# First octets convolved in halves, x turned by DMA, last states turned two slots on

## The edit

Five things are done.

1. Octets 0 to 3 are convolved in halves of four graphs. Octets 0 and 1 go through before step 0, octets 2 and 3 inside steps 0 and 1. Octet 0's inputs are loaded in halves.
2. The normalised x is split into high and low halves of f16 in `nat`, before it is turned; a DMA turns this pair into `half`. GpSimd adds the two halves into h, and ScalarE scales h back. TensorE's turn of x and the second set of h are gone.
3. The last states are turned in slots 18, 19, 20, 21 of a round, counted from its start, where they were turned in 20 to 23.
4. The later octets' adjacencies are turned in slots 3, 7, 11, 15 of a round, where it was 4, 7, 10, 13.
5. `z_gate` and `n_gate` have two buffers.

```diff
     def adjT_slot(o):
-        return ROUND * (o // OCTETS - 1) + 4 + 3 * (o % OCTETS) if o >= OCTETS else o - 10
-    def x1T_slot(o):
-        return ROUND * (o // OCTETS) + o % OCTETS - 4
+        return ROUND * (o // OCTETS - 1) + 3 + 4 * (o % OCTETS) if o >= OCTETS else None
     def hT_slot(o):
-        return ROUND * (o // OCTETS + 1) + o % OCTETS
+        return ROUND * (o // OCTETS) + ROUND - 2 + o % OCTETS
# SyncE
+                s = n + 1
+                if is_first_layer(s):
+                    wait(sp, nat0_lo_done, quads(octet_of(s)))
+                    wait(sp, z_mm, s - OCTETS + 1)
+                    sp.dma_start_transpose(
+                        half[:, s % OCTETS, :, :].rearrange("p t (b c) -> p (t b) c", c=P),
+                        nat[:, s % 2, :, :].rearrange("p t c -> p (t c)")).then_inc(half0_in[s % 2], 16)
# TensorE
-                for o in in_slot(x1T_slot, n):
-                    wait(pe, x1_done, o + 1)
-                    free_tile("x1T", o)
-                    for b in range(BATCH):
-                        last = nc.tensor.transpose(ps_l[:, cols(b)], x1_of(o)[:, cols(b)], ident[:])
-                    last.then_inc(x1T_mm, 1)
+            turn_adj(0, HALVES)
+            turn_misc()
+            convolve(0, HALVES)
+            pe.wait_ge(misc_set, 1)
+            linear(0, HALVES)
+            turn_top()
+            turn_adj(1, HALVES)
+            turn_weights()
+            convolve(1, HALVES)
+            linear(1, HALVES)
+            pe.wait_ge(turned_set, 3)
+            aggregate(0)
+            message_weights()
+            turn_adj(2, HALVES)
...
                     product(ps_rz, w_msgs[0], msgs, False, True).then_inc(r_mm, 1)
+                    if n < 2:
+                        convolve(n + 2, HALVES)
                     wait(pe, cand_done, n)
                     product(ps_n, w_state[2], state, True, True).then_inc(hn_mm, 1)
+                    if n < 2:
+                        linear(n + 2, HALVES)
# ScalarE, in slot n
+            def first_hi(s, parts):
+                o = octet_of(s)
+                wait(act, agg_mm, s - 1)
+                if is_first_layer(s - 2):
+                    wait(act, half0_in[s % 2], 16 * turned_back(s - 2))
+                for b, e in parts:
+                    wait(act, x1_done, quads(o, e))
+                    nc.scalar.activation(nat[:, s % 2, 0, cols(b, e)], x1_of(o)[:, cols(b, e)], ACT.Copy,
+                                         scale=MESSAGE_SCALE).then_inc(nat0_hi_done, (e - b) // QUAD)
...
+                if is_first_layer(n):
+                    wait(act, h0_sum_done, octet_of(n) + 1)
+                    nc.scalar.activation(h_of(n), h_of(n), ACT.Copy, scale=1.0 / MESSAGE_SCALE).then_inc(h0_done, 1)
+                if n < 2:
+                    first_norm(n + 2)
+                if is_first_layer(n + 2):
+                    first_hi(n + 2, WHOLE)
# VectorE, in slot n
+                if is_first_layer(n + 1):
+                    first_lo(n + 1, WHOLE)      # the low half into nat
...
+                if n < 2:
+                    for b, e in HALVES:
+                        residual(n + 2, b, e)
+                        first_sum(n + 2, b, e)
...
+                if n < 2:
+                    for b, e in HALVES:
+                        first_statistics(n + 2, b, e)
# GpSimd, in slot n, ahead of the difference of step n - 1
+                if is_first_layer(n):
+                    pool.wait_ge(half0_in[n % 2], 16 * turned_back(n))
+                    wait(pool, hT_mm, octet_of(n) - OCTETS + 1)
+                    nc.gpsimd.tensor_tensor(h_of(n), half[:, n % OCTETS, 0, :], half[:, n % OCTETS, 1, :], ALU.add)\
+                        .then_inc(h0_sum_done, 1)
                     wait(pool, h_done, s)
+                    if is_first_layer(s):
+                        wait(pool, h0_done, octet_of(s) + 1)
-                    nc.gpsimd.tensor_tensor(diff[:], h_of(s), n_gate[:], ALU.subtract).then_inc(diff_done, 1)
+                    nc.gpsimd.tensor_tensor(diff[:], h_of(s), n_gate[:, s % 2, :], ALU.subtract).then_inc(diff_done, 1)
```

More of the change, by code:

```diff
@@ L73, in layer_of, with is_first_layer, is_later_layer, quads @@
         return n % ROUND // OCTETS
+    def is_first_layer(n):
+        return is_step(n) and layer_of(n) == 0
+    def is_later_layer(n):
+        return is_step(n) and layer_of(n) > 0
     def last_step(o):
         return ROUND * (o // OCTETS) + ROUND - OCTETS + o % OCTETS
+    def quads(o, e=BATCH):
+        return 2 * o + e // QUAD
+    def pairs(n):
+        return (ROUND - OCTETS) * (n // ROUND) + n % ROUND - OCTETS + 1
+    def turned_pairs(n):
+        return (ROUND - OCTETS) // 2 * (n // ROUND) + (n % ROUND - OCTETS) // 2 + 1
+    def turned_back(n):
+        return OCTETS // 2 * (n // ROUND) + n % ROUND // 2 + 1
+    LODGERS = [(part, o) for o in range(OCTETS) for part in ("adjT", "conv", "lin")]
+    for n in range(LAST_SLOT + 1):
+        LODGERS += [("hT", o) for o in hT_at(n)]
+        LODGERS += [("lin", o) for o in adjT_at(n - 2)]
+        LODGERS += [("conv", o) for o in adjT_at(n - 1)]
+        LODGERS += [("adjT", o) for o in adjT_at(n)]
     with ExitStack() as ctx:
@@ L203, in resnorm_graph_kernel @@
         x1_done = sem("x1_done")
-        x1T_mm = sem("x1T_mm")
+        nat0_hi_done = sem("nat0_hi_done")
+        nat0_lo_done = sem("nat0_lo_done")
+        half0_in = [sem(f"half0_in{i}") for i in range(2)]
+        h0_sum_done = sem("h0_sum_done")
         h0_done = sem("h0_done")
@@ L300, in _, with turn_misc, turn_top, turn_weights @@
         def _(pe):
[L301 to L307, removed]
+            def turn_misc():
+                pe.wait_ge(first_in, 16 * 4)
+                for i, a in enumerate((w0_in, mask_in, bias_in)):
+                    last = nc.tensor.transpose(ps_rz[:, cols(i)], a[:], ident[:])
+                last.then_inc(misc_turned, 1)
+            def turn_top():
                 pe.wait_ge(top_rows_set, 1)
                 nc.tensor.transpose(ps_agg[:, cols(0)], top_rows[:], ident[:]).then_inc(top_turned, 1)
+            def turn_weights():
                 pe.wait_ge(weights_scaled, 2 * GATES)
@@ L382, in _, with wait_tile, turn_adj @@
[L382 to L386, removed]
+            def wait_tile(part, o, e):
+                i = LODGERS.index((part, o))
+                if i > 0:
+                    part, o = LODGERS[i - 1]
+                    wait(pe, {"adjT": normT_done, "conv": convT_done, "lin": s0_done, "hT": w_done}[part], quads(o, e))
+            def turn_adj(o, parts):
+                for b, e in parts:
+                    wait_adj(pe, o, b, e)
+                    wait_tile("adjT", o, e)
+                    for i in range(b, e):
+                        last = nc.tensor.transpose(ps_l[:, cols(i)], adj_raw[:, o % RAW, cols(i)], ident[:])
+                    last.then_inc(adjT_mm, (e - b) // QUAD)
@@ new lines, in convolve @@
+            def convolve(o, parts):
+                for b, e in parts:
+                    wait(pe, xd_done, quads(o, e))
+                    wait(pe, normT_done, quads(o, e))
+                    wait_tile("conv", o, e)
+                    for i in range(b, e):
+                        last = nc.tensor.matmul(ps_l[:, cols(i)], xd[:, cols(i)], normT[:, cols(i)],
+                                                start=True, stop=True)
+                    last.then_inc(conv_mm, (e - b) // QUAD)
@@ new lines, in linear, with turn_state @@
+            def linear(o, parts):
+                for b, e in parts:
+                    wait(pe, convT_done, quads(o, e))
+                    wait_tile("lin", o, e)
+                    for i in range(b, e):
+                        last = nc.tensor.matmul(ps_l[:, cols(i)], convT[:, cols(i)], w0T, start=True, stop=True)
+                    last.then_inc(lin_mm, (e - b) // QUAD)
+            def turn_state(o):
+                wait(pe, h_done, last_step(o) + 1)
+                wait_tile("hT", o, BATCH)
+                for i in range(BATCH):
+                    last = nc.tensor.transpose(ps_l[:, cols(i)], h[:, o % OCTETS, cols(i)], ident[:])
+                last.then_inc(hT_mm, 1)
@@ new lines, in aggregate @@
+            def aggregate(s):
+                wait(pe, adj01_done, octet_of(s) + 1)
+                wait(pe, agg_lo_done, s)
+                if is_later_layer(s):
+                    pe.wait_ge(nat_in[s % 2], 16 * turned_pairs(s))
+                for b, e in HALVES:
+                    if is_first_layer(s):
+                        wait(pe, nat0_lo_done, quads(octet_of(s), e))
+                    for i in range(b, e):
+                        edges = adj01[:, s // ROUND % 2, s % OCTETS, cols(i)]
+                        nc.tensor.matmul(ps_agg[:, cols(i)], nat[:, s % 2, 1, cols(i)], edges, start=True, stop=False)
+                        last = nc.tensor.matmul(ps_agg[:, cols(i)], nat[:, s % 2, 0, cols(i)], edges,
```

(225 more changed lines are left out.)

356 lines of the change are left out of this document (147 added, 209 removed).

## What the kernel has to compute

```python
def conv(x, adj, alpha, W, b):                 # layer 0
    A = adj * alpha[0] + eye(128)
    d = A.sum(axis=2) ** -0.5
    h = einsum('bij,bjf->bif', d[:, :, None] * A * d[:, None, :], x)
    return relu(einsum('bnf,of->bno', h, W) + b)

def gru_net(x, adj, mask, weight, w_ih, w_hh, b_ih, b_hh):   # layer 1
    A, h = (adj != 0), x
    for l in range(5):
        m = einsum('bnd,de->bne', h, weight[l])
        agg = einsum('bij,bid->bjd', A, m)
        h = gru_cell(agg, h, w_ih, w_hh, b_ih, b_hh)   # gates r, z, n
    return h * mask[..., None]

x = layernorm(x + conv(x, adj, ...))
x = layernorm(x + gru_net(x, adj, nodemask, ...))
```

## Where the time went without the edit

| what | value |
|---|---|
| time, median of 3 | 931.2 us |
| profiled execution: its own time / its span | 930.5 us / 928.7 us |
| TensorE busy | 826.8 us (89%) |
| VectorE, ScalarE, GpSimd busy | 676.0, 584.9, 529.7 us |
| TensorE busy from 300 to 500 us, granted clock | 196.92 of 200 us, 1.00 |
| TensorE busy from 60 to 100 us | 18.94 of 40 us |
| granted clock from 60 to 100 us, by stretches of 10 us | 0.50, 0.50, 0.84, 0.50 |

### Its profile

The page is one execution under the profiler, slowest core; times in us unless marked ns, Lnnn a source line. Parts: engine busy times, 40 slices in busy tenths (PEclk is TensorE's granted clock), DMA queues, the critical chain, the costliest instruction groups (busy, mean ns, idle before and its releaser), DMA issues.

```text
span 928.7 us, 13614 instructions
## 1 busy us (share of the span) xinstructions
PE 826.8 (89%) x5081; PEld 476.0 (51%) x5081; DVE 676.0 (73%) x875; ACT 584.9 (63%) x699; POOL 529.7 (57%) x398
## 2 busy tenths in 40 slices
PE   1564699999999998999999999999999999999941
PEld 1454445565555554656555555565655544444420
DVE  3444378888967797988886897888776886666643
ACT  0113765666677677776668578767677688666515
POOL 4213056686655486678646477767654666455544
PEclk9766799999999999999999999999999999999975
DMA  8000534452232453644224446532323335233103
GB/s 220 1 1 0 114 66 94 92 114 46 46 64 52 98 108 80 148 91 65 50 46 78 82 91 144 114 85 46 69 46 52 63 69 124 58 69 60 32 1 91
DMA packets 218206, 68.92 MB, mean 74 GB/s; under 512 B 167302, under 2 KB 218124, under 8 KB 218140
## 3 DMA queue, kind: packets, MB, share of 16 engines
q1 hardware_dynamic: 216320, 67.12, 34.6%
q10 hardware_dynamic: 1756, 0.86, 0.3%
q0 software_dynamic: 64, 0.07, 0.1%
HBM read 17.70 MB, written 8.39 MB: 28 GB/s over the span
## 4 chain that ended last, share of the span: by engine, by line
PE 66%; DVE 10%; POOL 10%; issue 7%; ACT 4%; DMA 2%; SPq 0%; POOLq 0%; ACTq 0%; DVEq 0%
PE ps_rz L331 11%; PE ps_rz L335 11%; PE ps_rz L333 11%; PE ps_n L335 5%; PE ps_n L331 5%; PE ps_n L333 5%; POOL diff L731 4%; POOL diff L734 4%; PE ps_l L372 4%; PE ps_l L365 3%; PE ps_agg L415 3%; PE ps_agg L414 3%; DVE h L680 2%; ACT x L455 2%; PE ps_l L357 2%
## 5 line engine op out<-in xcount | busy, mean ns | idle before, releaser
L731 POOL TENSOR_TENSOR diff<-h,n_gate 128x1024 f32<-128x1024 f32 x80 | 193.0, 2412 | 200.9 <-ACT n_gate L479 200.8
L734 POOL TENSOR_TENSOR diff<-diff,z_gate 128x1024 f32<-128x1024 f32 x80 | 188.4, 2355 | 6.3
L659 DVE SCALAR_TENSOR_TENSOR cand<-ps_n,bias_hn,r_gate 128x1024 f32<-128x1024 f32 x80 | 102.6, 1283 | 95.7 <-PE ps_n L335 70.1
L516 ACT ACTIVATE z_gate<-ps_rz,bias_rz,unscale 128x1024 f32<-128x1024 f32 x80 | 96.4, 1205 | 95.0 <-PE ps_rz L335 69.6
L479 ACT ACTIVATE n_gate<-cand,miscT,unscale 128x1024 f32<-128x1024 f32 x80 | 99.3, 1241 | 52.2 <-DVE cand L692 52.0
L673 DVE SCALAR_TENSOR_TENSOR agg_lo<-ps_agg,agg_hi 128x1024 f16<-128x1024 f32 x80 | 97.8, 1223 | 42.8 <-ACT agg_hi L508 42.8
L455 ACT ACTIVATE x<-x,shift,rstd 128x128 f32<-128x128 f32 x256 | 107.0, 483 | 21.1 <-POOL shift L723 21.1
L499 ACT ACTIVATE r_gate<-ps_rz,bias_rz,unscale 128x1024 f32<-128x1024 f32 x80 | 96.2, 1202 | 37.0 <-PE ps_rz L335 37.0
L611 DVE SCALAR_TENSOR_TENSOR half<-h,half 128x1024 f16<-128x1024 f32 x80 | 103.9, 1298 | 11.6 <-ACT half L526 10.9
L680 DVE TENSOR_TENSOR h<-n_gate,diff 128x1024 f32<-128x1024 f32 x80 | 97.5, 1219 | 19.5 <-POOL diff L734 19.3
L692 DVE TENSOR_TENSOR cand<-ps_n,cand 128x1024 f32<-128x1024 f32 x80 | 97.4, 1218 | 17.4 <-PE ps_n L335 17.0
(11 more groups left out here) (113 smaller groups left out, 1285.6 us busy)
## 6 DMA issues: line engine op xcount, KB each, us to landing
adj_raw<-in_adj_dram SPq DMA_DIRECT2D x16, 512.0 KB, 4.9
x<-in_x_dram SPq DMA_DIRECT2D x16, 512.0 KB, 5.6
out_dram<-x SPq DMA_DIRECT2D x16, 512.0 KB, 3.9
nat<-half SPq DMA_TRANSPOSE x80, 4.2
weight_in<-in_L_gnn_weight_dram ACTq DMA_DIRECT2D x1, 320.0 KB, 9.2
w_ih_in<-in_L_gnn_w_ih_dram ACTq DMA_DIRECT2D x1, 192.0 KB, 8.2
w_hh_in<-in_L_gnn_w_hh_dram ACTq DMA_DIRECT2D x1, 192.0 KB, 12.7
w_in<-in_L_gnn_W_dram ACTq DMA_DIRECT2D x1, 64.0 KB
```

The lines of the kernel that those rows point to most:

```text
L659: nc.vector.scalar_tensor_tensor(cand[:], ps_n[:], bias_hn[:], r_gate[:], ALU.add, ALU.mult)\
L731: nc.gpsimd.tensor_tensor(diff[:], h_of(s), n_gate[:], ALU.subtract).then_inc(diff_done, 1)
L734: nc.gpsimd.tensor_tensor(diff[:], diff[:], z_gate[:], ALU.mult).then_inc(zdiff_done, 1)
```

## Expected

TensorE was taken to set the end once the steps run, with preparation ahead and a tail behind; -20 - 13 + 24 - 6.5 = -15.5 turned 931.2 into about 916 us, 8 times in 10 between 896 and 934.

## Timing with the edit

Slower: a run takes 0.69% more time than it did.

The changed kernel took 938.1 us (median of 4, 935.5 to 938.7), the kernel before 931.0 us (median of 4). The ratio is 1.0069, 95% interval 1.0044 to 1.0093: slower by 7.2 us, where 916 had been forecast. The profiled execution took 935.5 us, its span is 933.1 us.

A forecast was written before the change was run, and what follows sets the result against it.

The forecast's parts named there:

- the steady part: Steps after the start: x's turn leaving TensorE takes 13 us off, GpSimd's stalls in layer 0's steps add 24.
- What bounds the kernel: Once the steps run, TensorE sets the end, busy 196.9 of 200 us from 300 to 500.
- Start: Before and in the first steps: step 0 begins 47 us earlier, steps 0 and 1 stretch by 27, net -20.
- TensorE relieved of the turn of x, -13: In the steps: turning x leaves TensorE, 1.10 us for each of twelve later octets, -13 us.
- GpSimd's loop, +24: Layer 0's four steps: a 12.3 us loop against 9.4 of TensorE, 8 us stall on each of three rounds.
- a slack of 2: In layer 0's steps: 2 us taken off the stall of each round before it was put at 8 us.
- Tail, -6.5: After the last state: two rounds of turning and adding go, -8.5; their turning costs 2 inside the steps.
- The sum: Whole kernel: -20 - 13 + 24 - 6.5 = -15.5 us, from 931.2 to about 916 us.
- The strongest way to a slower kernel: 12.3 us loop holds a few slots longer each round, octets 2 and 3 stall first steps 45 us: 942 us.

## Looking back

### Why the prediction was wrong: the moved slots filled GpSimd's loop in more steps than were counted

The step that failed is the steady part: 13 us were to come off because TensorE no longer turns x, and the moved adjacency slots were put at nothing; those steps grew by 13.5 us instead. The main cause of the outcome is GpSimd. The change starts the steps 60 us earlier and shortens the tail by 7, but in the slots where it puts two of GpSimd's side jobs next to each other, the loop through GpSimd and VectorE takes longer than TensorE's work, and TensorE waits for it. The first four steps of round 1, those of layer 0, took 12.0 to 13.5 us instead of 9.5 to 10.0. With nothing but the adjacency slots put back the kernel took 911.1 us instead of 938.1, and with GpSimd's sum of the halves cut to an eighth as well (seven graphs of eight keep an old state in rounds 1 to 3) it took 890.6 us. That 911.1 lies near the forecast of 916 is in part luck: in that run's trace the start came out 11 us better than forecast and the stall in the first steps of the rounds 4 better, and the 13 us of relief did not show.

- **What bounds the kernel.** That TensorE sets the end once the steps run, 196.9 busy of 200 us, was right before the change and no longer after it: in the same 200 us it was busy 187.0. The Trainium skill, "Trainium Kernel Development and Optimization", section "Performance Expectations", calls matmul busy time a bad metric for closeness to the roofline; no run here measures the roofline, but TensorE's busy time did hide the loss, with 826.8 us before and 826.1 us after while the time grew.
- **Start.** It was said that step 0 would start 47 us earlier and the first steps stretch by 27, net -20. They measured 60.4 and 28.0, net -32.4. The halves overlapped better than estimated; the stretch was right to a microsecond, but no run isolates its parts.
- **TensorE relieved of the turn of x, -13.** This is the step that failed, twice. Its size came from the 1.10 us that eight transposes span in the chain ahead of step 0, times twelve octets. In the steps they cost less: at the end of round 1 such a turn spans 1.04 us, but the next matmul starts 0.87 us behind its start (474.73 and 475.60). By step lengths it is 0.6: the four steps with the four turns of x took 38.1 us, four plain ones 35.6, and steps of the kernel before that turn last states took 9.5 us, plain ones 8.9. So twelve turns are worth about 7 us (no run had them alone). And the term left out the fourth part of the change, the adjacency slots at 3, 7, 11, 15. Four slots behind its own adjacency an octet's statistics come due, and with a spacing of four that is the slot of the next octet's adjacency, where GpSimd also scales x: scales of 2.7 us, from the first operation to the end of the last, and 1.9 us of scaling x stand ahead of the difference. Instead of -13 the steps outside the first six of rounds 1 to 3 and the first four of round 0 grew by 13.5 us (5.2, 4.1, 3.9 and 0.3 in the four rounds). With the statistics moved one slot on for three octets of four and no work removed the kernel took 920.3 us; with the adjacency slots put back these steps took 0.3 us less than in the kernel before, so the slots account for the whole growth. Even then the relief did not show as -7: last states are now turned in slots 18 and 19, where none were before, at 0.6 us each by the same step lengths.
- **GpSimd's loop, +24.** It was said that in the first four steps of rounds 1 to 3 a sum of 2.4, scales of 2.5, difference and product of 4.8, h and statistics of 2.6 would make a loop of 12.3 us against TensorE's 9.4, and that this, less a slack of 2, costs 8 us a round. The mechanism was right, and steps of 12.0 and 12.3 came. The term was too small. By its own numbers it is 9.6 a round, not 8 (four times 2.9, less 2), and no slack showed: the four steps grew by 11.9, 13.1 and 11.0 us. The two steps behind them shrank by 5 in all, which leaves 31. Two things were not in the loop as forecast. In step 2 the root of the degrees for the next adjacency stands in GpSimd's queue as well, and the power in the scales behind it took 2.58 us instead of 1.65, so that step took 13.5. And step 0 was held by the first norm's scales of the last octet from slot 19, ahead of its sum; with the adjacency slots put back it took 9.9 us. With the sum alone cut to an eighth the kernel took 916.1 us, each cut of 1.7 us coming through whole except in step 2 of rounds 1 and 2.
- **Tail, -6.5.** Measured -7.3 between the last `r_gate` and the end. Two rounds of turning and adding had been read as going; that was right. Of the 2 us that their turning was to cost inside the steps, 0.6 showed in the last step but one (9.5 us, before 8.9).
- **The sum.** With the start at -32.4 and the tail at -7.3, -39.7 in place of -26.5, the loop at +31 in place of +24 and the other steps at +13.5 in place of -13, the two traces lie 4.4 us apart; the medians lie 7.2 apart. The strongest way to a slower kernel had the loop hold a few slots longer in each round, which came, though by another pair of jobs than the one named, and lost 45 us in the first steps, where 28 were lost.

### What to carry to other kernels

When a program is a list of slots, draw up each in-order engine's jobs slot by slot after a move, above all the one that looks idle: GpSimd was busy 62% of the span, and yet TensorE waited behind its queue. Here steps 1 and 3 of round 1 took 9.4 and 10.1 us with the sum but without the scales, 10.6 and 10.9 with the scales and an eighth of the sum, and 12.3 and 12.7 with both: two side jobs in one slot cost what one alone did not. So a spacing should not equal the distance between a job's own stages. Price a relieved pipelined engine by the change in step length between steps with and without the work, not by the span of the work.

### What the runs showed of the hardware that was not expected

GpSimd's power over 128x8 took 1.65 us in most places but 2.58 at 300.88, where it began 0.12 us behind VectorE's `nat<-x,nat`, which reads two tiles of SBUF; the addition `deg` took 1.02 instead of 0.20 beside VectorE's h. VectorE suffers as well: its pattern of the adjacency took 0.68 us in six places, but in slot 7 of the changed kernel it took 2.63 and ended after GpSimd's product, which had begun just before it:

```profile
362.32 2.63 DVE L735 TENSOR_SCALAR adj<-adj_raw 128x1024 f16<-128x1024 f32 x1
```

GpSimd at that time:

```profile
362.05 2.35 POOL L957 TENSOR_TENSOR diff<-diff,z_gate 128x1024 f32<-128x1024 f32 x1
```

This is no exception: nine of the changed kernel's 16 patterns began 0.16 to 0.27 us behind such a product and took 2.63 to 2.74 us. In slot 3 the order was the other way round. VectorE began first and kept its 0.68 us, and GpSimd's difference, 2.36 at other places, took 2.82. VectorE, then GpSimd:

```profile
318.02 0.68 DVE L735 TENSOR_SCALAR adj<-adj_raw 128x1024 f16<-128x1024 f32 x1
```

```profile
318.09 2.82 POOL L954 TENSOR_TENSOR diff<-h,n_gate 128x1024 f32<-128x1024 f32 x1
```

The Trainium skill, "SBUF — State Buffer", section "Who interferes with whom", says that VectorE and GpSimd share one port pair as an exclusive lock, taken by whichever begins first. In these two pairs the trace agrees: 362.05 + 2.35 = 364.40, and VectorE's operation ended at 364.95. Not every overlap did so: the power that began at 288.29 us, 0.20 ahead of VectorE's `nat<-x,nat`, kept its 1.65 us, and VectorE's operation its 1.21, which a lock held for the whole of the power would not give.

The power over four graphs took 1.01 us and over eight 1.65, so halving the octets costs GpSimd 0.4 us more for each pair of halves, beside the fixed 0.2 us of each of the four small operations around it.
